# Down products and Gelu by six tiles, candidate sums placed first, zero matmuls in the first units: an attention and expert layer on one core

## The diff under test

Down products and their Gelu are made for six tiles at a time (8 Gelu activations in place of 17), and the Gelu results lie in 24 slots in place of 15; the lower bound 46 on the position of the first down product goes. The candidate sums wish for a position one half-unit sooner from the third tile on, and all of them choose their positions ahead of GpSimd's other late work. `FILLED` becomes 10: in units 0 to 9 `probs_T` runs a zero matmul of 256 columns behind its first wait and ahead of its second. As an engine runs its pieces in order of position, a piece that is placed earlier also waits earlier.

```diff
+DOWNS = [list(range(t, min(t + 6, NT))) for t in range(0, NT, 6)]
+DOWN_OF = {t: d for d, tiles in enumerate(DOWNS) for t in tiles}
-XRING, HRING, GRING = 4, 4, 5
+XRING, HRING, GSLOTS = 4, 4, 24
-EARLY_FRONTS, FOLD, FILLED = 2, 0, 0
+EARLY_FRONTS, FOLD, FILLED = 2, 0, 10
 # pool_positions
-    wish = [(2 * slot_after("first", t, 5) + (4 if t < 2 else 6), "sums", t) for t in range(NT)]
+    wish = [(2 * slot_after("first", t, 5) + (4 if t < 2 else 5), "sums", t) for t in range(NT)]
...
-    for at_least, what, i in sorted(wish):
+    for at_least, what, i in sorted(wish, key=lambda w: (w[1] != "sums", w)):
 # late_positions
     for k, tiles in enumerate(LATE):
-        wish.append((max(tail_pos(SET_OF[tiles[-1]], XN2T) + 1, 46), 0, "down", k))
         if k < len(LATE) - 2:
             wish.append((POOL_POS["weigh", k] + 2, 1, "uT", k))
+    for d, tiles in enumerate(DOWNS):
+        wish.append((tail_pos(SET_OF[tiles[-1]], XN2T) + 1, 0, "down", d))
 # TensorE
-            def down(k):
+            def down(d):
...
-                for i, t in enumerate(LATE[k]):
+                for i, t in enumerate(DOWNS[d]):
                     last = mm(W1[:, i * NC:(i + 1) * NC], xn2T[:, xslot(t), :], w_down[:], start=True, stop=True)
 # ScalarE
-            def gelu(k):
-                n = len(LATE[k])
-                act.wait_ge(down_ps, k + 1)
-                wait(act, u_ready, k + 1 - GRING)
-                run(gel[:, gslots(k)], W1[:, 0:n * NC].rearrange("p (t c) -> p t c", t=n),
+            def gelu(d):
+                n, at = len(DOWNS[d]), DOWNS[d][0] % GSLOTS
+                act.wait_ge(down_ps, d + 1)
+                wait(act, u_ready, late_end(DOWNS[d][-1] - GSLOTS))
+                run(gel[:, at:at + n], W1[:, 0:n * NC].rearrange("p (t c) -> p t c", t=n),
                     ACT.Gelu).then_inc(gel_ready, 1)
 # GpSimd, weigh (and VectorE, last_weigh, likewise)
-                pool.wait_ge(gel_ready, k + 1)
+                pool.wait_ge(gel_ready, DOWN_OF[LATE[k][-1]] + 1)
```

More of the change, by code:

```diff
@@ L302, in build @@
         lsum1 = sb("lsum1", [128, NC])
-        gel = sb("gel", [128, TS * GRING, NC])
+        gel = sb("gel", [128, GSLOTS, NC])
         u = sb("u", [128, NS, 128])
@@ L384, in gslots @@
         def gslots(k):
-            return slice(TS * (k % GRING), TS * (k % GRING) + len(LATE[k]))
+            return slice(LATE[k][0] % GSLOTS, LATE[k][-1] % GSLOTS + 1)
         def xslot(t):
@@ L577, in tail_xn2T @@
                 last.then_inc(xn2T_ps, 1)
-            def down(k):
-                if k == 0:
+            def down(d):
+                if d == 0:
                     pe.wait_ge(ffn_loaded, 48)
-                for i, t in enumerate(LATE[k]):
+                for i, t in enumerate(DOWNS[d]):
                     last = mm(W1[:, i * NC:(i + 1) * NC], xn2T[:, xslot(t), :], w_down[:], start=True, stop=True)
@@ L700, in _ @@
                     fold_keys(j - FOLD)
-            pe.wait_ge(gel_ready, len(LATE))
+            pe.wait_ge(gel_ready, len(DOWNS))
             pe.wait_ge(out_ready, len(LATE) - 2)
@@ L804, in tail_xn2T @@
                     act.wait_ge(sim_ps, 2 * SETS[g - XSETS][-1] + 2)
-                    act.wait_ge(down_ps, LATE_OF[SETS[g - XSETS][-1]] + 1)
+                    act.wait_ge(down_ps, DOWN_OF[SETS[g - XSETS][-1]] + 1)
                 run(xn2T[:, xslot(SETS[g][0]):xslot(SETS[g][-1]) + 1], W1[:, 0:n * 128].rearrange("p (t d) -> p t d", t=n),
                     ACT.Copy).then_inc(xn2T_ready, 1)
-            def gelu(k):
-                n = len(LATE[k])
-                act.wait_ge(down_ps, k + 1)
-                wait(act, u_ready, k + 1 - GRING)
-                run(gel[:, gslots(k)], W1[:, 0:n * NC].rearrange("p (t c) -> p t c", t=n),
+            def gelu(d):
[3 more added lines that the diff above has]
+                run(gel[:, at:at + n], W1[:, 0:n * NC].rearrange("p (t c) -> p t c", t=n),
                     ACT.Gelu).then_inc(gel_ready, 1)
@@ L992, in last_weigh @@
                 dve.wait_ge(last_chain, 8)
-                dve.wait_ge(gel_ready, k + 1)
+                dve.wait_ge(gel_ready, DOWN_OF[t] + 1)
                 wait(dve, uT_ps, late_end((t - NS)))
```

## The computation

```python
h = patches @ W.T + b                                   # 64 x 92 x 128
h = h + attn(layernorm(h))                              # 8 heads of 16, 92 x 92 scores
x = layernorm(h)
q = (x @ W_q).reshape(b, n, 2, HEADS, DIM_KEY).transpose(2, 0, 1, 3, 4)
sim = jnp.einsum('pbnhd,hkpd->pbnhk', q, keys)          # 2 x 8 heads x 64 keys per token
sx, ix = top_k(sim[0], 16); sy, iy = top_k(sim[1], 16)
all_scores = (sx[..., :, None] + sy[..., None, :]).reshape(b, n, HEADS, 256)
scores, pk_idx = top_k(all_scores, 16)                  # pk_idx is a place in the 16 x 16 sums
hid = gelu(jnp.einsum('bnd,bnhkd->bnhk', x, down_embed[pk_idx]))
hid = softmax(scores) * hid
h = h + jnp.einsum('bnhk,bnhkd->bnd', hid, up_embed[pk_idx])
```

## Baseline

| what | value |
|---|---|
| time, median of 3 | 686.05 us |
| profiled execution | 687.5 us, span 685.6 us |
| busy: VectorE | 614.5 us (90%) |
| busy: TensorE | 558.2 us (81%) |
| busy: ScalarE | 440.0 us (64%) |
| busy: GpSimd | 420.1 us (61%) |
| function table loads ahead of the Gelu (line 813) | 17, 21.8 us, mean 1283 ns |
| VectorE busy from 200 to 300, 300 to 400, 400 to 500, 500 to 600 us | 99.41, 95.87, 96.42, 98.28 us |
| VectorE busy from 0 to 40 and 40 to 80 us | 15.18 and 26.58 us |
| TensorE's granted clock from 10 to 20, 20 to 30, 30 to 40, 40 to 50 us | 1.00, 0.67, 0.50, 0.98 |

### One profiled run, no edit

One profiled execution on the slowest core, in us unless ns is written; L12 is line 12 of the kernel. 1 busy time (PEld: TensorE's weight loads), 2 busy tenths in 40 slices (PEclk: granted clock), 3 DMA queues, 4 the chain that ended last, 5 costly groups with the idle time before them and its releaser, 6 DMA issues. The chain is left out here.

```text
span 685.6 us, 17009 instructions
## 1 busy us (share of the span) xinstructions
PE 558.2 (81%) x3380; PEld 422.6 (62%) x3380; DVE 614.5 (90%) x5378; ACT 440.0 (64%) x1438; POOL 420.1 (61%) x997
## 2 busy tenths in 40 slices
PE   8999896987889989787889788878978989676323
PEld 5787675764667767655668666656766766543212
DVE  3436899688999999989899997999999999999995
ACT  3247776774776877857676676766757678556311
POOL 2013433565677778587575758766847597668485
PEclk9689998899997999999997999998998899765555
DMA  6000010000100101000010101000010000000000
GB/s 143 1 18 19 21 30 15 6 22 14 30 18 19 29 19 30 19 18 14 17 30 20 29 19 30 6 18 25 20 29 18 12 14 19 1 1 13 12 3 27
DMA packets 23396, 14.54 MB, mean 21 GB/s; under 512 B 12682, under 2 KB 22972, under 8 KB 23228
## 3 DMA queue, kind: packets, MB, share of 16 engines
q1 hardware_dynamic: 23148, 13.19, 7.7%
q10 hardware_dynamic: 144, 0.26, 0.2%
HBM read 7.59 MB, written 3.01 MB: 15 GB/s over the span
## 5 line engine op out<-in xcount | busy, mean ns | idle before, releaser
L767 ACT ACTIVATE probs<-ps,negm 92x92 f32<-92x92 f32 x512 | 128.9, 337 | 60.0 <-DVE negm L945 59.7
L913 DVE MATCH_REPLACE8 sims<-best,sims 128x64 f32<-128x64 f32 x736 | 144.1, 221 | 0.0
L1153 POOL TENSOR_TENSOR cand<-less 128x32 f32<-128x32 f32 (+5 forms) x506 | 124.3, 284 | 9.5 <-POOL less L1140 7.0
L592 PE MATMUL ps<-w_sim,xn2T 128*128 128x512 f32 x184 | 110.6, 687 | 2.4 <-ACT sims L820 1.6
L504 PE MATMUL ps<-kT,qT 128*92 128x368 f32 x256 | 111.3, 519 | 0.7 <-DMA kT<-k_all 0.6
L528 PE MATMUL ps<-vx,probsT 92*92 92x17 f32 x1024 | 104.6, 236 | 0.0
L528 PEld LDWEIGHTS ps<-vx,probsT 92*92 92x92 f32 x1024 | 102.7, 174 | 0.0
L911 DVE MAX8 best<-sims 128x8 f32<-128x64 f32 x736 | 99.0, 221 | 0.4 <-ACT sims L820 0.3
L916 DVE MAX8 best<-sims 128x8 f32<-128x64 f32 x736 | 98.7, 223 | 0.0
L1120 POOL TENSOR_SCALAR var<-ss 128x1 f32<-128x1 f32 (+2 forms) x64 | 12.2, 191 | 138.3 <-ACT junk L722 98.3
L945 DVE TENSOR_REDUCE negm<-ps 92x4 f32<-92x368 f32 x128 | 68.3, 536 | 25.9 <-PE ps L504 25.9
(11 more groups left out here) (125 smaller groups left out, 1220.9 us busy)
## 6 DMA issues: line engine op xcount, KB each, us to landing
xT<-x_dram SPq DMA_DIRECT2D x32, 186.0 KB, 2.6
kT<-k_all SPq DMA_DIRECT2D x240, 11.5 KB, 1.8
out_dram<-out_sb SPq DMA_DIRECT2D x14, 192.0 KB, 2.1
sims<-qkpack_dram SPq DMA_DIRECT2D x1, 768.0 KB
w_tok<-wpack_dram ACTq DMA_DIRECT2D x1, 256.0 KB, 3.4
w_att<-wpack_dram SPq DMA_DIRECT2D x1, 256.0 KB, 5.8
out_dram<-out_sb SPq DMA_DIRECT2D x1, 128.0 KB, 1.8
out_dram<-out_sb SPq DMA_DIRECT2D x2, 64.0 KB, 1.6
```

Of the source, the lines that this page charges most:

```text
L592: mm(FB[:], xn2T[:, xslot(t), :], w_sim[:, k * HALF:(k + 1) * HALF], start=True, stop=True).then_inc(sim_ps, 1)
L767: last = run(probs[j % 2][:, i, :], S[j % 3][0:NP, i * NP:(i + 1) * NP], ACT.Exp, bias=negm[:, j % 8, i:i + 1])
L913: last = dve.match_replace(out=src, in_to_replace=best[:, at, p, h, 0:8], in_values=src, imm_value=TAKEN)
L1153: last = tt(dst, sx, sy, ALU.add)
```

## Expected

VectorE was taken to set the end, so each microsecond of its waits removed comes off: 686 us less 9 (sums), 3 (Gelu) and 0.5 (zero matmuls) gives about 674 us, range 663 to 684.

## On the chip

The kernel now needs 3.5% less time.

The changed kernel takes 664.07 us (median of 4 runs, 663.83 to 665.52) against 686.2 us beside it: ratio 0.9654, 95% interval 0.958 to 0.9727, by the ratio some 24 us less.

A forecast was written before the change was run, and what follows sets the result against it.

The forecast's parts named there:

- the sums: VectorE's 17.4 us of waits for GpSimd's candidate sums: placing sums first and sooner gives about 9 us back.
- the Gelu: ScalarE drops nine activations and about 18 table loads; of 8.8 us late waits for scores, 3 go.
- the zero matmuls: TensorE's front, 24 to 40 us: a full clock returns some 8 us, cost up to 5; counted 0 to 1.
- The fear for the other side: Clock falls anyway, zero matmuls cost 6 us, GpSimd waiting earlier delays layer norms: about 689 us; slower by over 2%: 0.05.

## Afterwards

### Why the prediction was right in direction and too small

The forecast was a gain of some 12 us, with the larger chance (0.52) on a change within 2%; the gain was 3.5%, some 24 us. Two terms of the sum were too small: the sums, taken at 9 us, gave 14.2, and the Gelu, taken at 3 us, gave 7.4 beside them. One step failed outright: the zero matmuls were to mend a fallen clock for a little more than they cost, but the same front held the clock without them in four of five other kernels, and no run shows a gain from them.

**The main cause: the order of GpSimd's work.** VectorE sets the end, and it waited for candidate sums that stood behind selections and weights in GpSimd's fixed program. With the two lines on the sums changed (the wish one half-unit sooner, and the sums served ahead of the other late work) and nothing else, the kernel took 0.9735 of the time before (0.9651 to 0.9819), of the 0.9654 (0.958 to 0.9727) that the whole change gave, and VectorE's waits for sums fell from 17.4 to 3.2 us. Either line alone gave 0.9771 and 0.9821.

**Sums: mechanism right, size too small.** The prediction took VectorE's waits as the price and expected 9 of 17.4 us back, because layer norms would still stand ahead of the sums. 14.2 us went with the sums alone changed. The layer norm did stay directly ahead (at 138.53 us, with the sums of the sixth tile at 139.10), but it was late work that had made the sums late. The move was also larger than the prediction took it: it had a quarter of the tiles two units sooner, and in the two programs 30 of the 46 sums stand sooner, 14 of them by three to five half-units. GpSimd had room for it: in the changed kernel it waits 51.8 us for VectorE's sorted values, where it waited 23.7, and VectorE stays full from 200 to 500 us.

**Gelu: the term was mis-sized, and it hangs on the sums.** Nine Gelu activations and 18 table loads went (35 loads before, 17 after), and ScalarE's busy time fell by 23.8 us, near the 23 us counted. The step taken was that 3 of the 8.8 us of late waits for scores (behind 80 us) would go. One of these waits, of 1.44 us, counts as late only because the front was long in before's profile: it ended at 84.39 us there and at 76.78 us with the sums alone changed. Behind it 7.4 us are left, and with six-tile Gelu alone 5.9 of them went, but 5.7 us came back as longer waits for sums (14.2 to 19.9 us), and the time fell by only 0.8% (0.3% to 1.4%). With the sums changed too there was nothing to turn into: late waits for scores fell from 7.6 us (sums alone) to 1.4 us (sums and Gelu), and the profiled span from 665.0 to 657.6 us, 7.4 us. That is one execution of each; the ratios, 0.9735 and 0.9667, have overlapping intervals. The Trainium skill, in "ScalarE: Activation LUTs", section "What ACT_TABLE_LOAD costs", gives about 1283 ns per load and 1380 ns more for a drain. The trace agrees on the load (mean 1283 ns) and shows no such drain: ahead of the 17 Gelu of before and of their 17 loads ScalarE was idle for 0.2 and 0.3 us in all.

**Zero matmuls: the step failed.** The prediction read the half clock from 24 to 40 us as a property of the kernel, which the zero matmuls might mend, and counted a gain of 0 to 1 us. The five other profiled kernels without zero matmuls run the same front, and in four of them the clock stood at 1.00 in that stretch; behind the same idle gap of 1.23 us it fell in some executions and held in others. The kernel before itself was profiled once. What is left is their price, by one execution of each kernel: each pushes the next transposition back by 0.43 us (17.43 to 17.86 us), VectorE's wait for its first sums ended at 61.97 us with them and at 59.39 us without, and the span was 662.0 us with and 657.6 us without, 4.4 us. The two ratios, 0.9654 with them and 0.9667 without, don't tell the kernels apart, and alone the zero matmuls gave 1.0054 (1.0 to 1.0109): no gain, and a cost that the traces show and the times don't settle. The Trainium skill says in "TensorE: Matmul & The Clock Gate", section "What's actually happening", that the chip's activity window runs freely and doesn't start with the kernel, so that the point of a transition varies between runs. That the same front fell in one run here and held in another fits with this, but no run shows it to be the reason. The two profiled kernels with zero matmuls both held the clock in the front, but in both it fell to 0.50 later, for some 3 us between 66 and 72 us, where it stood at 1.00 in the six others. Some 7 us behind the fall VectorE had one wait for scores (1.36 and 1.38 us) that the kernel without them doesn't have; it may be part of the 4.4 us. Whether zero matmuls prevent a fall in the front stays open. So does what sets one off.

**The fear for the other side** was that sums that wait earlier would hold up the layer norms, and the waits for sums return as waits for scores. They didn't: with the sums' two lines alone changed the waits for scores, counted behind the wait of 1.44 us, were 7.6 us, and 7.4 before.

**The sum.** By the profiles, the sums gave back 14.2 us (waits for sums behind 80 us) and the Gelu 7.4 us, and the zero matmuls took 4.4. That makes 17.2 us. The other 6.4 of the 23.6 us between the two profiled spans are mostly the front of before's profiled execution: with the sums alone changed, a change that doesn't touch the front, its first wait for sums ended at 59.45 us in place of 67.06. The forecast of 674 us was 10 us too high. In the profiles, sums and Gelu, taken at 12 us, gave 21.6; the rest, mostly the fallen clock of that one execution, gave 6.4 more, which the runs give no reason to credit to the change: that part is luck; and the zero matmuls, taken as a gain of 0.5 us, cost 4.4.

### What to carry to other kernels

Where one engine is nearly full, price a change by that engine's waits, and ask of each wait what ran on the releasing engine in the meantime: late work that nobody waits for belongs behind the piece that the full engine needs next. A gain that lies ahead of another wait of the same engine turns into that wait, so such changes are judged together. A clock level in one profile is one execution's: before it is a term of the sum, look whether a second profile of the same front shows it. And count waits from the same piece of work on, not from the same microsecond: a cut at 80 us put one wait of 1.44 us on different sides in two kernels.

### What the runs showed of the hardware

TensorE's granted clock differed between kernels whose front is the same, one execution of each. Behind the same idle gap of 1.23 us it stayed at 1.00 in four, fell to 0.50 for some 17 us (23.4 to 40.1 us) in one, and for some 3 us in another. In both kernels with zero matmuls it held there and fell for some 3 us between 66 and 72 us instead. In the long fall VectorE's wait for its first sums ended at 67.06 us, against 59.45 with the clock held: 7.6 us.
